# Two norms between an attention, an FFN and a scan: from stages of their own to tile by tile inside the neighbouring stages

## The edit

The norm stages `norm1` and `norm2` are gone. `TileNorm` holds the same steps for one tile, on engines in an order that is written out. In the attention's last turn, tiles 0 to 3 (whose output pieces come in slots 5 to 7) are taken in slots 6 and 7, and tiles 4 to 7 in the tail, on the banks that the attention has free. The first gate and the first up product of batch 0 run there too, as soon as tiles 0 to 3 are split, with their weights loaded and split in the last turn. Behind the down projection each tile is normalised while the next tile's products run; the transposes of tile t - 2 follow the products of tile t. The power of the variance stays on GpSimd, for one column at a time where it was four; the shift goes to VectorE in one operation. The weights of dt take the place of the zeros in the FFN's twelfth (unused) gate block, so that they are split by the FFN's loop; their load and split at the scan's start are gone, and the loop of the FFN has its first step unrolled on TensorE. The output x of the second layer is stored from `acc`, tile by tile.

```diff
+    def moments(self, dve, r, t, src):
+        m = self.m
+        if r == 1:
+            dve.wait_ge(self.x_done, t + 1)
+        dve.bn_stats(m.stats[:, r, t, :], src).then_inc(self.stat_done[r], 1)
+        dve.wait_ge(self.stat_done[r], t + 1)
+        dve.bn_aggr(m.mv[:, r, t, :], m.stats[:, r, t, :]).then_inc(self.mom_done[r], 1)
+    def set_half(self, pool):
+        pool.memset(self.m.half[:, :], -0.5).then_inc(self.half_set, 1)
+        pool.wait_ge(self.half_set, 1)
+    def inverse(self, pool, r, t):
+        m = self.m
+        pool.wait_ge(self.mom_done[r], t + 1)
+        pool.tensor_scalar(m.inv[:, r, t:t + 1], m.mv[:, r, t, 1:2], EPS, None, ALU.add).then_inc(self.eps_done[r], 1)
+        pool.wait_ge(self.eps_done[r], t + 1)
+        pool.tensor_tensor(m.inv[:, r, t:t + 1], m.inv[:, r, t:t + 1], m.half[:, :], ALU.pow).then_inc(self.inv_done[r], 1)
+    def shift(self, dve, r, t):
+        m = self.m
+        dve.wait_ge(self.inv_done[r], t + 1)
+        dve.scalar_tensor_tensor(out=m.shift[:, r, t:t + 1], in0=m.mv[:, r, t, 0:1], scalar=-1.0, in1=m.inv[:, r, t:t + 1],
+                                 op0=ALU.mult, op1=ALU.mult).then_inc(self.shift_done[r], 1)
+    def normed(self, act, t, src):
+        m = self.m
+        act.wait_ge(self.shift_done[0], t + 1)
+        if t >= 2:
+            act.wait_ge(self.x_done, t - 1)
+        act.activation(m.delta[t % 2][:, :], src, ACT.Identity, bias=m.shift[:, 0, t:t + 1],
+                       scale=m.inv[:, 0, t:t + 1]).then_inc(self.delta_done, 1)
+    def add(self, dve, t, x):
+        dve.wait_ge(self.delta_done, t + 1)
+        dve.tensor_tensor(self.g.acc[:, t, :], self.m.delta[t % 2][:, :], x, ALU.add).then_inc(self.x_done, 1)
+    def normed_sum(self, act, t):
+        m = self.m
+        act.wait_ge(self.shift_done[1], t + 1)
+        if t >= 2:
+            act.wait_ge(self.tr_done, t - 1)
+        act.activation(m.xn[t % 2][:, :], self.g.acc[:, t, :], ACT.Identity, bias=m.shift[:, 1, t:t + 1],
+                       scale=m.inv[:, 1, t:t + 1]).then_inc(self.xn_done, 1)
+    def turn(self, pe, t, bank):
+        pe.wait_ge(self.xn_done, t + 1)
+        for k in range(HT):
+            mm = pe.transpose(bank[:, k * P:(k + 1) * P], self.m.xn[t % 2][:, k * P:(k + 1) * P], self.g.ident[:, :])
+        mm.then_inc(self.tr_done, 1)
+    def high(self, act, t, bank):
+        act.wait_ge(self.tr_done, t + 1)
+        act.activation(self.g.xnT_hi[:, :, t * P:(t + 1) * P], bank[:, :].rearrange("p (k n) -> p k n", k=HT),
+                       ACT.Copy).then_inc(self.hi_done, 1)
+    def low(self, dve, t, bank):
+        dve.wait_ge(self.hi_done, t + 1)
+        dve.tensor_tensor(self.g.xnT_lo[:, :, t * P:(t + 1) * P], bank[:, :].rearrange("p (k n) -> p k n", k=HT),
+                          f32(self.g.xnT_hi[:, :, t * P:(t + 1) * P]), ALU.subtract).then_inc(self.lo_done, 1)
...
                     if last:
+                        for n in range(3):
+                            sp.dma_start(head.scale_sb[:, n:n + 1], head.scales_in[n].broadcast_to([P, 1]))\
+                              .then_inc(head.scales_loaded, 16)
+                        for n in range(2):
+                            sp.dma_start(head.w_raw[n][:, :, :], head.w_in[0, n]).then_inc(head.w_loaded[n], 16)
+                        for t in range(TT):
+                            if t >= 2:
+                                sp.wait_ge(norm.x_done, t - 1)
+                            sp.dma_start(norm.m.spare[t % 2][:, :], x_in[t * P:(t + 1) * P, :])\
+                              .then_inc(x_loaded[t % 2], 16)
...
+                        norm.inverse(pool, 0, 0)
+                        norm.inverse(pool, 1, 0)
+                        norm.inverse(pool, 0, 1)
+                        for n in range(2):
+                            pool.wait_ge(head.w_hi_done[n], 1)
+                            pool.tensor_tensor(head.w_lo[n][:, :, :], head.w_raw[n][:, :, :],
+                                               f32(head.w_hi[n][:, :, :]), ALU.subtract).then_inc(head.w_lo_done[n], 1)
+                        for r, t in ((0, 2), (1, 1), (0, 3), (1, 2), (1, 3), (0, 4), (0, 5), (1, 4), (0, 6), (1, 5), (0, 7), (1, 6),
+                                     (1, 7)):
+                            norm.inverse(pool, r, t)
...
                     for i in range(SLOTS):
                         exp_of(i, 0)
                         exp_of(i, 1)
                         hi_of(i, 0)
+                        if last and i == 6:
+                            normed(0)
+                        if last and i == 7:
+                            normed(1)
                         exp_of(i, 2)
                         if i >= 1:
                             turn(i - 1)
+                        if last and i == 6:
+                            ffn_hi(0)
+                            norm.normed_sum(act, 0)
+                        if last and i == 7:
+                            normed(2)
+                            high(0)
                         exp_of(i, 3)
                         hi_of(i, 1)
                         if i >= 1:
                             out_hi(i - 1)
+                        if last and i == 6:
+                            ffn_hi(1)
+                        if last and i == 7:
+                            norm.normed_sum(act, 1)
...
+                    if last:
+                        turn(SLOTS - 1)
+                        normed(3)
+                        norm.normed_sum(act, 2)
+                        out_hi(SLOTS - 1)
+                        high(1)
+                        norm.normed_sum(act, 3)
+                        high(2)
+                        normed(4)
+                        high(3)
+                        normed(5)
+                        norm.normed_sum(act, 4)
+                        normed(6)
+                        high(4)
+                        norm.normed_sum(act, 5)
+                        high(5)
+                        normed(7)
+                        norm.normed_sum(act, 6)
+                        high(6)
+                        norm.normed_sum(act, 7)
+                        high(7)
+                        return
...
+                            if last and (i, q) == (6, 0):
+                                norm.shift(dve, 0, 0)
+                            if last and (i, q) == (6, 2):
+                                add(0)
+                            if last and (i, q) == (6, 3):
+                                norm.shift(dve, 1, 0)
+                            if last and (i, q) == (7, 0):
+                                norm.shift(dve, 0, 1)
+                            if last and (i, q) == (7, 1):
+                                moments(0, 2)
+                            if last and (i, q) == (7, 2):
+                                add(1)
+                                norm.shift(dve, 0, 2)
+                            if last and (i, q) == (7, 3):
+                                norm.shift(dve, 1, 1)
                         over_sum(i, QT - 1)
+                        if last and i == SLOTS - 1:
+                            break
                         take(i, 1)
+                        if last and i in (5, 6):
+                            moments(0, i - 5)
                         if i >= 1:
                             out_lo(i - 1)
+                    if last:
+                        out_lo(SLOTS - 2)
+                        for q in range(QT - 1):
+                            turn(SLOTS - 1, q)
+                        take(SLOTS - 1, 1)
+                        moments(0, 3)
+                        add(2)
+                        norm.shift(dve, 0, 3)
+                        low(0)
+                        norm.shift(dve, 1, 2)
+                        add(3)
+                        out_lo(SLOTS - 1)
+                        low(1)
+                        norm.shift(dve, 1, 3)
+                        take_piece(("o0", 1))
+                        moments(0, 4)
+                        low(2)
+                        norm.shift(dve, 0, 4)
+                        take_piece(("o1", 1))
+                        moments(0, 5)
+                        add(4)
+                        norm.shift(dve, 0, 5)
+                        low(3)
+                        norm.shift(dve, 1, 4)
+                        take_piece(("o2", 1))
+                        moments(0, 6)
+                        add(5)
+                        norm.shift(dve, 0, 6)
+                        low(4)
+                        norm.shift(dve, 1, 5)
+                        take_piece(("o3", 1))
+                        moments(0, 7)
+                        add(6)
+                        norm.shift(dve, 0, 7)
+                        low(5)
+                        norm.shift(dve, 1, 6)
+                        add(7)
+                        low(6)
+                        norm.shift(dve, 1, 7)
+                        low(7)
```

(163 more changed lines are left out.)

111 lines of the change are left out of this document (60 added, 51 removed).

## The computation

```python
x = x + _layernorm(attention(_layernorm(x)))    # 32 heads, 8 groups, softmax with a distance bias, w_o
x = x + _layernorm(ffn(_layernorm(x)))          # down(silu(gate(x)) * up(x)), inner width 1376
x = x + _layernorm(mamba(_layernorm(x)))        # in_proj, conv, chunked scan, gated norm, out_proj
x = x + _layernorm(lora(_layernorm(x)))

def _layernorm(x, axis=-1, eps=1e-05):
    m = jnp.mean(x, axis=axis, keepdims=True)
    v = jnp.var(x, axis=axis, keepdims=True)
    return (x - m) / jnp.sqrt(v + eps)
```

## Baseline

| | |
|---|---|
| time of 3 runs | 3054.32 us median (3049.14 to 3055.4) |
| the profiled execution | 3048.25 us, span 3046.5 us |
| TensorE busy | 2802.9 us, 92% of the span |
| VectorE, ScalarE, GpSimd busy | 62%, 49%, 35% |

### One profiled run, no edit

How to read it: one execution, slowest core, us unless ns; L and a number is a source line. 1 busy time by engine, 2 the same in 40 slices (tenths; PEclk the granted TensorE clock), 3 DMA queues, 4 the chain that set the end, 5 groups by cost and what they waited for, 6 DMA issues and landing times.

```text
span 3046.5 us, 47442 instructions
## 1 busy us (share of the span) xinstructions
PE 2802.9 (92%) x14440; PEld 2192.5 (72%) x14440; DVE 1895.2 (62%) x3662; ACT 1483.4 (49%) x2472; POOL 1076.6 (35%) x873
## 2 busy tenths in 40 slices
PE   7999999999959969999999999999999999999998
PEld 5777777777748756777777777777777777777776
DVE  3655565556544237666766766766766766767686
ACT  2433344334435227456556456456456456456453
POOL 1111111111000013554554554554554554554553
PEclk9999999999979969999999999999999999999998
DMA  3100001100012113222222222222222122122221
GB/s 118 56 25 31 31 28 31 31 28 26 17 45 72 31 58 116 64 68 71 63 68 77 56 68 71 63 68 72 62 68 80 53 68 81 53 68 80 61 77 42
DMA packets 111924, 178.76 MB, mean 59 GB/s; under 512 B 25296, under 2 KB 37312, under 8 KB 111616
## 3 DMA queue, kind: packets, MB, share of 16 engines
q1 hardware_dynamic: 111728, 176.31, 19.9%
HBM read 164.98 MB, written 11.27 MB: 58 GB/s over the span
## 4 chain that ended last, share of the span: by engine, by line
PE 39%; issue 10%; DVE 6%; POOL 6%; ACT 1%; SPq 0%; DMA 0%; DVEq 0%; POOLq 0%; ACTq 0%
PE scan_ps_a L87 6%; PE scan_ps_a L89 6%; PE scan_ps_a L88 6%; PE scan_ps_r L2287 4%; PE scan_ps_out L87 3%; PE scan_ps_out L88 3%; PE scan_ps_out L89 3%; POOL scan_w_lo L1449 2%; PE scan_ps_r L2299 2%; PE scan_ps_r L2310 2%; PE scan_ps_l L2273 2%; DVE scan_cv L1877 1%; PE scan_ps_l L2274 1%; DVE scan_dec L1920 1%; POOL scan_y L1479 1%
## 5 line engine op out<-in xcount | busy, mean ns | idle before, releaser
L1449 POOL TENSOR_TENSOR scan_w_lo<-scan_w_raw,scan_w_hi 128x512 fp32r<-128x512 f32 x288 | 403.7, 1411 | 533.1 <-ACT scan_w_hi L1585 533.1
L87 PE MATMUL scan_ps_a<-all_xnT_hi,scan_w_hi 128*128 128x512 f32 x1152 | 481.2, 418 | 16.2 <-issue 13.7
L89 PE MATMUL scan_ps_a<-all_xnT_hi,scan_w_lo 128*128 128x512 f32 x1152 | 453.6, 394 | 0.0
L88 PE MATMUL scan_ps_a<-all_xnT_lo,scan_w_hi 128*128 128x512 f32 x1152 | 453.1, 393 | 0.0
L1877 DVE SCALAR_TENSOR_TENSOR scan_cv<-scan_ps_a,scan_conv,scan_cv 128x511 f32<-128x511 f32 (+2 forms) x480 | 358.6, 747 | 144.8 <-ACT scan_cv L1614 133.5
L1920 DVE TENSOR_TENSOR scan_dec<-scan_dec,scan_cbm 128x512 f32<-128x512 f32 x256 | 277.1, 1114 | 26.6 <-ACT scan_dec L1662 26.5
L87 PE MATMUL scan_ps_out<-scan_wo_hi,scan_yg_hi 128*128 128x512 f32 x512 | 216.7, 423 | 63.7 <-DVE scan_yg_lo L1977 62.4
L87 PEld LDWEIGHTS scan_ps_a<-all_xnT_hi,scan_w_hi 128*128 128x128 f32 x1152 | 218.2, 189 | 76.5 <-issue 27.0
L519 ACT ACTIVATE attn_prob<-attn_prob,attn_row_min 128x128 f32<-128x128 f32 (+3 forms) x256 | 144.2, 563 | 259.5 <-DVE attn_row_min L617 256.2
L89 PEld LDWEIGHTS scan_ps_a<-all_xnT_hi,scan_w_lo 128*128 128x128 f32 x1152 | 218.2, 189 | 48.3
L88 PEld LDWEIGHTS scan_ps_a<-all_xnT_lo,scan_w_hi 128*128 128x128 f32 x1152 | 218.5, 190 | 45.0 <-issue 3.8
(11 more groups left out here) (307 smaller groups left out, 6546.3 us busy)
## 6 DMA issues: line engine op xcount, KB each, us to landing
scan_w_raw<-in_m_w_in SPq DMA_DIRECT2D x289, 256.0 KB, 2.7
scan_ecs<-ecs_scratch SPq DMA_DIRECT2D x96, 256.0 KB, 3.9
scan_wo_raw<-in_m_w_out SPq DMA_DIRECT2D x64, 256.0 KB, 2.9
attn_wq_raw<-in_w_qk SPq DMA_DIRECT2D x40, 256.0 KB, 2.8
attn_wo_raw<-in_w_o SPq DMA_DIRECT2D x32, 256.0 KB, 2.8
all_acc<-in_w_gate_up SPq DMA_DIRECT2D x24, 256.0 KB, 2.7
val_scratch<-attn_prob SPq DMA_DIRECT2D x16, 256.0 KB, 2.3
attn_val<-val_scratch SPq DMA_DIRECT2D x16, 256.0 KB, 2.6
```

What stands on the lines that cost most here:

```text
L87: pe.matmul(out, l_hi, r_hi, start=start, stop=False)
L88: pe.matmul(out, l_hi, r_lo, start=False, stop=False)
L89: return pe.matmul(out, l_lo, r_hi, start=False, stop=stop)
L1449: pool.tensor_tensor(w_lo[n % RING][:, :, :], w_raw[n % RAW][:, :, :], f32(w_hi[n % RING][:, :, :]), ALU.subtract).then_inc(w_lo_done, 1)
```

## A guess before measuring

TensorE was taken to bound both stretches bordering on the norms and to idle inside the norm stages. Savings of about 22 us before the FFN and 19 before the scan made 41, from 3054 to 3013 us, range 3003 to 3025.

## Timing with the edit

Run time went down by 1.6%.

The changed kernel took 3001.56 us (median of 4 runs, 2998.34 to 3005.04) where the kernel before took 3053.02 us in the same comparison: a ratio of 0.9836, with a 95% interval of 0.982 to 0.9853. A second comparison, with five runs of the change and nine of the kernel before on one chip, gave 3002.20 against 3049.39 us, a ratio of 0.9843 (0.9828 to 0.9859). The gain is 51.5 us in the first and 47.2 us in the second. The profiled execution took 3003.41 us, with a span of 3001.6 us.

A forecast was written before the change was run, and what follows sets the result against it.

The forecast's parts named there:

- the first gap: From the attention's last product to the FFN's first, 37.1 us with TensorE idle; the change was to remove about 22 us.
- the second gap: From the down projection's last product to the scan's first, 36.2 us; the change was to save about 19 us.
- The delay of the attention's last slots: Four tiles normalised inside the attention's last two slots were to cost 3 us of delay.
- the norm of the last tiles: In the attention's tail VectorE falls behind on the last four tiles, ending about 16 us after the last attention product.
- the step into the FFN's block: A barrier of 2 us between the norm of the attention's last tiles and the FFN's phase.
- The two FFN products that run in that wait: Two of the FFN's four first products, about 6 us, already done when its phase starts near 888.
- One tile's chain on VectorE: Behind the down projection, about 7.6 us per tile with hand-overs, just keeping up with a tile each 7.48 us.
- GpSimd's two steps: In a tile's norm behind the down projection, the power and an add before it, about 1.5 us each.
- the chain was put at 11 us: Behind the down projection's last tile, 11 us of norm steps are left before the scan.
- the barrier: Between the last tile's norm and the scan, 2 us are left.
- The transposes: TensorE's transposes between the down projection's tiles add some 4 us over the stage.
- together 41 us, from 3054 to 3013: The savings of about 22 us before the FFN and 19 us before the scan, summed as the whole gain.

## Afterwards

### Why the forecast was right about the cause and its range too high

**The cause holds.** The forecast was that TensorE stands idle during both norm stages and that the change fills that time; a faster kernel was given 0.96. The main cause of the gain is shown: with the first norm put back as a stage, and all else left as changed, the kernel took 3028.61 us, against 3002.20 us for the change and 3049.39 us for the kernel before. So 26.4 us belong to the first gap and 20.8 us to the second by the times, 22.7 and 19.5 us by the traces. TensorE's clock stood at 0.56 and 0.54 in the two stretches of the kernel before that hold the norm stages. The Trainium skill's page "TensorE: Matmul & The Clock Gate", in its section on the clock gate, says that the throttled state is the default and that activity releases it; the trace agrees in the 187.7 us of products between them, where the clock was 0.97. It does not agree behind the second gap: there the 96 products of dt kept TensorE busy for 20.5 us without a pause, and the clock stayed at 0.50 to their end.

**The first gap, forecast at 22 us, measured 22.7.** Its terms missed in both directions, so that the sum came out this close is in part luck. The delay of the attention's last slots was put at 3 us. It is 4.8: 62.2 us from the last weight split to the last product, against 57.4 us. Four transposes of 0.35 us were not counted, and TensorE's wait for VectorE grew, with a slower group of matmuls behind it. The same group of eight matmuls in the attention's tail, before:

```profile
851.87 0.96 PE L741 MATMUL attn_ps_t<-all_ident,attn_prob 128*128 128x128 f32 x7 [1.38 <-DVE attn_probT L633]
...
853.57 2.39 PE L753 MATMUL attn_ps_o<-attn_probT,attn_val 128*128 128x512 f32 x8 [0.73 <-DVE attn_probT L633]
```

and after:

```profile
852.33 0.96 PE L1005 MATMUL middle_ps_bank<-all_ident,attn_prob 128*128 128x128 f32 x7 [2.16 <-DVE attn_probT L820]
854.02 3.97 PE L1017 MATMUL middle_ps_bank<-attn_probT,attn_val 128*128 128x512 f32 x8 [0.73 <-DVE attn_probT L820]
```

The wait is 0.8 us longer, and the group behind it takes 3.97 us instead of 2.39. In the four traces with the first norm in the attention's tail the wait was 2.2 us and the group took 3.9 to 4.6 us. In the four without it the wait was 1.4 us; there the group took 2.39 us in three and 4.08 us in one, a trace of the kernel before. So a slow group came with every longer wait, but the shorter wait did not always spare it. Against that, the norm of the last tiles ended 14.3 us after the attention's last product, where 16 was forecast, and the step into the FFN's block took 1.2 us, not 2. The two FFN products that run in that wait were put at 6 us; with them back in the loop the kernel took 5.2 us more. The lower clock behind the gap stayed: the first twelve products of the FFN's loop took 5.26 us after and 4.96 us before.

**The second gap, forecast at 19 us, measured 19.5.** One tile's chain on VectorE took 6.5 us and not 7.6, mainly because GpSimd's two steps, put at 1.5 us, took 0.22 us (the add) and 0.57 us (the power of one column, which had taken 1.04 us for four). It mattered little, as forecast: a tile comes every 7.95 us, so TensorE sets the pace and the chain shows only behind the last tile. There it and the step into the scan took 13.0 us, as forecast, but by two errors that cancel: the chain was put at 11 us and took 10.0, the barrier was put at 2 us and the step took 3.0. The transposes cost 3.7 us, forecast 4. Leaving out the load of the dt weights is 3.7 us of this gap: with the load put back, the first projection came 37.2 us after the last down product instead of 33.5.

**The step that failed is the last one, "together 41 us, from 3054 to 3013", with 3003 as the low end.** It took the two gaps for the whole gain, put the change in the scan at nothing without a reason, and took the median of three runs as the base. The measured time is 3001.56 us. The two gaps gave 42.1 us and not 41, the smallest part of the difference of 11 us. The rest lies in the two other terms. The base, 3054.32 us, was high: four runs in the first comparison had a median of 3053.02 us, and nine runs on another occasion one of 3049.39 us, between 3043.73 and 3056.16 us. And the scan's stretch from the first projection to the end was 4.7 us shorter on the mean: 1893.4 us in five traces of kernels with all or part of the change, 1898.2 us in three traces of the kernel before. The gaps and the scan together are 46.8 us, close to the 47.2 us of the comparison with nine runs; of the 51.5 us of the first comparison they leave 4.7 us that no trace places. A range that reached only 10 us below its middle left no room for such a base.

**What stays open** is whether the change made the scan shorter, and how. The first traces of the two kernels differ in this stretch by 1.3 us only (1897.8 and 1896.5 us), and the two further traces of the kernel before were taken on another chip than four of the five, so a difference between chips is a rival that no run excludes. On the chip of the second comparison, 47.2 us less the 42.1 us of the gaps leave 5 us, but the interval of that gain reaches from 43 to 52 us. The scan's instructions are the same, but for the dt load and the third slot of its weight ring, which now lies in other memory; no run took these apart in the scan. The stretch was shorter with the dt load put back too (1889.6 us, in one trace), so leaving out the load is not needed for it. The drops of the granted clock, which come at different places in each execution, do not settle it: the missing share of the clock, added up over the stretch in steps of 5 us, comes to 50.5 to 54.6 us in the three traces before and 45.4 to 54.0 us in the five others.

### What to carry to other kernels

A norm stage between two stages that are bound by TensorE costs its whole length and the products at the lower clock behind it; cut into tiles and laid over the products on either side, it costs the chain of its last tile and some transposes (here 37 and 36 us became 15.5 and 13.0, with 3.7 us of the second from the dt load that was left out). The products at the lower clock stayed, behind the waits that were left. What counts is not that the chain is short, but that it is shorter than the time in which TensorE brings a tile: 6.5 against 7.95 us behind the down projection, where it kept up; in the attention's tail, where TensorE needs about 2.8 us for a tile's products, it did not, and independent products placed in the remaining wait were worth their full 5 us. When a forecast is an absolute time, the spread of the base has to be in its range: three runs of a kernel whose runs spread over 12 us fix it to a few us only.

### What the runs showed of the hardware that was not expected

- The 96 products of the dt projection, which follow a stretch of idle time, ran at the lower clock from end to end in both kernels and with the load put back: 20.5 us, one each 0.214 us, at a granted clock of 0.50. The filled gap did not change that; the projections behind them began 0.43 us apart and were 0.23 us apart 4.7 us later in the first trace of the change, and 2.6 us later in that of the kernel before.
- A wait of TensorE that grew from 1.4 to 2.2 us was followed by a group of matmuls that took 3.97 us instead of 2.39; the granted clock between 850 and 860 us was 0.83, where the kernel before had 1.00. One of three traces of the kernel before had such a group, of 4.08 us, behind a wait of 1.37 us.
- GpSimd's power of one column took 0.57 us, that of four columns 1.04 us, so a power for each tile costs less on a chain than one for half of the tiles.
- The scan, with the same products, took 1889.6 to 1900.0 us in eight traces, and the five with all or part of the change lie lower by 4.7 us on the mean, with the chip as a rival cause.
